# Post-norm decoder layer: one batch's output projection and the feed-forward weights placed in the attention of the other

## What was changed

Within a step of attention, PE now computes the projection between the scores and the values product. The Wo projection of batch 0 is computed in groups 9 and 10, its turning to rows in 11 and 12, and its sums, statistics, normalisation, sizes and quantisation on DVE in groups 11 to 15. The FFN weights are loaded ahead of that into SBUF that the values of batch 0 had held; ACT scales and rounds them in groups 13 and 15 (before: DVE, after attention), DVE clips them in groups 14 and 15, and half of them are transposed in group 15. The two Wo projections of batch 1 come after attention, one ahead of FFN tile 0 and one between tiles 0 and 1, and batch 1's token work is spread over tiles 1 and 2. The FFN's loops are unrolled on PE, ACT, DVE and SP.

```diff
@@ -341,21 +348,18 @@
...
-            sp.dma_start(b1_sb[:], b1.unsqueeze(0).broadcast_to([P, FF])).then_inc(ld_fb, 16)
-            sp.dma_start(b2_sb[:], b2.unsqueeze(0).broadcast_to([P, D])).then_inc(ld_fb, 16)
-            with sp.Fori(0, TT // 2) as it:
...
-                    dst = out.rearrange("b (i p) d -> (b i) p d", p=P)[ds(2 * it + j, 1)].rearrange("o p d -> p (o d)")
-                    sp.dma_start(dst, y_out[:, j]).then_inc(y_st[j], 16)
+                    sp.dma_start(b1_sb, b1.rearrange("(a f) -> a f", f=S).unsqueeze(0).broadcast_to([P, 2, S])).then_inc(ld_fb, 16)
+                    sp.dma_start(b2_sb, b2.unsqueeze(0).broadcast_to([P, D])).then_inc(ld_fb, 16)
+                if g == PAIRS + 5:
+                    sp.wait_ge(ot_pe, DK)
+                    sp.dma_start(wf_raw[:, 0].rearrange("p (a d) -> p a d", d=D), w1.rearrange("(a p) d -> p a d", p=P)).then_inc(ld_wf, 16)
+                    sp.dma_start(wf_raw[:, 1].rearrange("p (a f) -> p a f", f=FF), w2.rearrange("(a p) f -> p a f", p=P)).then_inc(ld_wf, 16)
+
+            for i in range(TT):
+                sp.wait_ge(y3_done, i + 1)
...
@@ -566,9 +583,39 @@
...
             def weight_sizes(n, k):
-                act.wait_ge(ld_wf, 16 * (1 + DK))
-                act.activation((ct_hi, ct_lo)[n][:, k, M:2 * M].rearrange("p (a f) -> p a f", f=S), wf_raw[n][:, 2 * k:2 * k + 2], ACT.Abs,
+                act.wait_ge(ld_wf, 32)
+                act.activation(wf_abs[:, 2 * n + k], wf_raw[:, n, FF * k:FF * (k + 1)], ACT.Abs,
                                accum_out=wsum[:, 2 * k + n:2 * k + n + 1]).then_inc(wq_abs, 1)
+
+            def weights_scaled(n):
+                act.wait_ge(wq_step, 2)
+                act.wait_ge(idb_done, 3)
+                act.activation(wf_raw[:, n], wf_raw[:, n], ACT.Identity, bias=round_at, scale=wscale[:, n:n + 1]).then_inc(wq_scaled, 1)
+
+            def weights_whole(n):
+                act.wait_ge(wq_clipped, n + 1)
+                act.activation(wf_q[:, n], wf_raw[:, n], ACT.Identity, bias=unround_at).then_inc(wq_done, 1)
...
+            def attended(b, o, bank):
+                act.wait_ge(ot_pe, DK * b + o + 1)
+                act.activation(o_t[:, o, S * b:S * (b + 1)], ps[:, bank], ACT.Identity, bias=bo_sb[:, o:o + 1]).then_inc(ot_done, 1)
...
@@ -600,75 +647,68 @@
...
-                if u >= LAST - 2:
-                    for k in range(2):
-                        weight_sizes(k, u - LAST + 2)
+                if (g, step) in ((9, 3), (10, 3)):
+                    attended(0, g - 9, 7)
+                if (g, step) == (11, 3):
+                    weight_sizes(0, 0)
+                    weight_sizes(0, 1)
+                if (g, step) == (12, 0):
+                    weight_sizes(1, 0)
+                    weight_sizes(1, 1)
+                if g == 13 and step >= 2:
+                    weights_scaled(step - 2)
+                if (g, step) == (14, 3):
+                    squares(0)
+                if g == 15 and step < 2:
+                    weights_whole(step)
+                if (g, step) == (15, 2):
+                    ff_weights(0)
+            ff_weights(1)
+            whole_tokens(0)
             inverse(GROUPS - 1)
+            ff_weights(2)
             result_upper(GROUPS - 1)
 
...
             tables(GELU_SET)
-            for o in range(DK):
-                attended(0, o)
-            attended(1, 0)
...
-            squares(0)
-            for n in range(2):
-                ff_weights(n)
-            attended(1, 1)
-            for n in range(2, 4):
-                ff_weights(n)
-            whole_tokens(0)
-            hidden(0, 0)
-            squares(1)
...
-            with act.Fori(0, TT // 2 - 1) as it:
-                for j in range(2):
-                    tile(2 * it + j, j)
-            for j in range(2):
-                tile(TT - 2 + j, j, 1 - j)
+
+            hidden(0)
+            ff_weights(3)
+            hidden_squares(0)
+            hidden(1)
+            attended(1, 0, 0)
+            for i in range(TT):
+                rounded(i)
+                if i + 1 < TT:
+                    hidden_squares(i + 1)
+                if i == 2:
+                    whole_tokens(1)
+                transposed(i)
+                if i + 2 < TT:
+                    hidden(i + 2)
+                if i == 0:
+                    attended(1, 1, 1)
+                if i == 1:
+                    squares(1)
...
@@ -908,18 +948,80 @@
...
-            def weights_scaled():
+            def weights_scale():
...
-                dve.wait_ge(wq_step, 2)
-                for n in range(2):
-                    dve.tensor_scalar(wf_raw[n], wf_raw[n], wscale[:, n:n + 1], ROUND, ALU.mult, ALU.add).then_inc(wq_step, 1)
+
+            def weights_clipped(n):
+                dve.wait_ge(wq_scaled, n + 1)
+                dve.tensor_scalar(wf_raw[:, n], wf_raw[:, n], ROUND - 1.0, ROUND + 1.0, ALU.max, ALU.min).then_inc(wq_clipped, 1)
+
+            def token_sums(b, tiles, banks):
+                for i in tiles:
+                    dve.wait_ge(y2_pe, i // 2 + 1)
+                    dve.tensor_tensor(x1[:, i], ps[:, banks[i // 2 % 2], (i % 2) * D:(i % 2 + 1) * D], x1[:, i], ALU.add).then_inc(ln2_step, 1)
...
             for u in range(LAST + 1):
                 g, step = divmod(u, STEPS)
                 clip(u)
+                if (g, step) == (13, 0):
+                    weights_scale()
...
@@ -942,88 +1044,54 @@
...
-                if step == 0 and g in (PAIRS + 1, PAIRS + 2):
-                    out_weights_lower(g - PAIRS - 1)
+                if g == PAIRS + 1 and step < DK:
+                    out_weights_lower(step)
+                if (g, step) in ((11, 3), (12, 3)):
+                    token_sums(0, range(2 * (g - 11), 2 * (g - 11) + 2), (7, 7))
+                if (g, step) in ((12, 1), (13, 1)):
+                    token_moments(0, range(2 * (g - 12), 2 * (g - 11)))
+                if (g, step) == (13, 2):
+                    token_variances(0)
+                if (g, step) == (13, 3):
+                    token_norms(0, range(0, 2))
+                if (g, step) == (14, 1):
+                    token_norms(0, range(2, 4))
+                if (g, step) == (14, 3):
+                    token_sizes(range(0, 2))
+                    weights_clipped(0)
+                if (g, step) == (15, 0):
+                    weights_clipped(1)
+                    token_sizes(range(2, 4))
+                if (g, step) == (15, 1):
+                    token_squares(0)
+                    token_scales(0)
+                if g == 15 and step >= 2:
+                    token_whole(0, range(2 * (step - 2), 2 * (step - 1)))
             add(LAST)
             fold(GROUPS - 1)
-            weights_scaled()
-            norm(GROUPS - 1)
-            result_lower(GROUPS - 1)
...
-            for n in range(2):
-                dve.wait_ge(wq_step, 3 + n)
-                dve.tensor_scalar(wf_raw[n], wf_raw[n], ROUND - 1.0, ROUND + 1.0, ALU.max, ALU.min).then_inc(wq_step, 1)
-            for n in range(2):
-                dve.wait_ge(wq_step, 5 + n)
-                dve.tensor_scalar(wf_q[:, n].rearrange("p (a f) -> p a f", f=S), wf_raw[n], ROUND, None, ALU.subtract).then_inc(wq_done, 1)
-            dve.memset(round_at, ROUND).then_inc(idb_done, 1)
...
-
-            def tile(i, j, first=False, ahead=2):
-                scale(i, j)
-                if ahead >= 1:
-                    sizes(i + 1, 1 - j)
-                whole(i, j)
-                if not first:
-                    outputs(i - 1, 1 - j)
-                if ahead >= 1:
-                    mean_square(i + 1, 1 - j)
-                if ahead == 2:
-                    dve.wait_ge(hq_step, 5 * i + 5)
-                    hidden(i + 2, j)
-                if not first:
-                    finish(i - 1, 1 - j)
-
-            hidden(1, 1)
-            tile(0, 0, True)
-            dve.wait_ge(y3_base, B)
-            with dve.Fori(0, TT // 2 - 2) as it:
-                for j in range(2):
-                    tile(2 * it + 1 + j, 1 - j)
-            for n in range(2, -1, -1):
-                tile(TT - 1 - n, 1 - n % 2, ahead=n)
-            outputs(TT - 1, 1)
-            finish(TT - 1, 1)
+            hidden(0)
+            norm(GROUPS - 1)
+            result_lower(GROUPS - 1)
+            hidden(1)
+            sizes(0)
+            mean_square(0)
+            for i in range(TT):
+                scale(i)
+                if i + 1 < TT:
+                    sizes(i + 1)
+                if i == 2:
+                    token_squares(1)
+                whole(i)
+                if i == 1:
+                    token_sums(1, range(BT, TT), (1, 6))
+                    token_moments(1, range(BT, TT))
+                    token_variances(1)
+                if i == 2:
+                    token_scales(1)
+                    token_whole(1, range(BT, TT))
+                if i:
+                    outputs(i - 1)
```

(246 more changed lines are left out.)

201 lines of the change are left out of this document (71 added, 130 removed).

## The program it belongs to

```python
# x: (2, 512, 256) f32, ctx: (2, 1024, 256) f32, mask: (2, 1024) bool
x = layernorm(x + mamba2(x, W_in, conv_w, conv_b, dt_bias, A_log, D, norm_w, W_out))

# cross attention, 16 heads of 64
q, (k, v) = heads(x @ Wq), heads(split(ctx @ Wkv))
sim  = clip(where(mask, (q @ k.T) * 64 ** -0.5, -big), -5, 5)
att  = softmax(sim) @ v                       # back to (2, 512, 1024)
x = layernorm(x + att @ Wo + bo)

# feed-forward with quantised tokens and ternary weights, F = 1024
def bitlinear(x, w, b):
    r = x * rsqrt(mean(x * x) + 1e-5)
    s = 127 / clip(max(abs(r)), 1e-5)
    xq = clip(round(r * s), -128, 127) / s
    t = 1 / clip(mean(abs(w)), 1e-5)
    wq = clip(round(w * t), -1, 1) / t
    return xq @ wq.T + b
x = layernorm(x + bitlinear(gelu(bitlinear(x, w1, b1)), w2, b2))
```

## Baseline

| | |
|---|---|
| median of 3 runs | 588.56 us (588.28 to 591.35) |
| profiled execution: its own time, its span | 589.75 us, 588.0 us |
| busy over the span | PE 520.7 us (89%), DVE 467.7 us (80%), ACT 338.1 us (57%), POOL 60.2 us (10%) |
| matmul clock granted, 200 to 400 us | 1.00 of full speed |
| matmul clock granted, 530 to 545 us | 0.50 to 0.54 |
| projection, normalisation, FFN (after 488 us) | about 100 us |

### Its profile

The page is one execution under the profiler, slowest core; times in us unless marked ns, Lnnn a source line. Parts: engine busy times, 40 slices in busy tenths (PEclk is TensorE's granted clock), DMA queues, the critical chain, the costliest instruction groups (busy, mean ns, idle before and its releaser), DMA issues.

```text
span 588.0 us, 7747 instructions
## 1 busy us (share of the span) xinstructions
PE 520.7 (89%) x2938; PEld 294.9 (50%) x2939; DVE 467.7 (80%) x614; ACT 338.1 (57%) x424; POOL 60.2 (10%) x65
## 2 busy tenths in 40 slices
PE   5798898997989999999999999999999997963563
PEld 3344676775864444544454445444544434741332
DVE  4696397875375888898889889998898899578994
ACT  1776766644035666566656666666566673164772
POOL 4000034244310000000000000000000000014111
PEclk9899899999898999999999999999999998995865
DMA  5316210002301000000000000040000001000000
GB/s 148 142 22 122 52 35 19 20 1 72 109 0 36 1 19 18 19 1 18 20 18 2 19 18 19 11 150 20 18 1 0 1 1 43 3 1 0 19 28 27
DMA packets 25652, 18.71 MB, mean 32 GB/s; under 512 B 3984, under 2 KB 24384, under 8 KB 25616
## 3 DMA queue, kind: packets, MB, share of 16 engines
q1 hardware_dynamic: 25616, 18.23, 11.0%
HBM read 16.58 MB, written 1.25 MB: 30 GB/s over the span
## 4 chain that ended last, share of the span: by engine, by line
PE 63%; DVE 16%; issue 10%; ACT 8%; POOL 1%; DMA 1%; POOLq 0%; ACTq 0%; DVEq 0%
PE ps L1321 15%; PE ps L1271 12%; PE ps L1309 9%; PE ps L1164 7%; PE ps L1359 4%; DVE e_buf L865 3%; PE ps L1253 3%; PE ps L1330 3%; PE ps L1120 2%; DVE r L892 2%; DVE r L890 2%; ACT r L579 2%; ACT r L577 1%; DVE att L898 1%; PE ps L1208 1%
## 5 line engine op out<-in xcount | busy, mean ns | idle before, releaser
L566 ACT ACTIVATE e_buf<-ps,m_bias 128x1024 f32<-128x1024 f32 x128 | 135.2, 1107 | 11.4 <-PE ps L1309 11.3
L1321 PE MATMUL ps<-e_buf,v_all 128*64 128x512 f32 x512 | 124.9, 609 | 3.2 <-DVE e_buf L865 1.7
L865 DVE TENSOR_SCALAR e_buf<-e_buf 128x2048 f32<-128x2048 f32 x64 | 78.0, 1218 | 6.9 <-ACT e_buf L566 6.8
L876 DVE TENSOR_TENSOR e_sum<-e_sum,e_buf 128x2048 f32<-128x2048 f32 x32 | 73.0, 2283 | 0.0
L1321 PEld LDWEIGHTS ps<-e_buf,v_all 128*64 128x64 f32 x512 | 32.5, 137 | 68.7 <-issue 56.0
L542 ACT ACTIVATE k_hi<-ps 128x512 fp32r<-128x512 f32 x32 | 19.2, 600 | 73.2 <-PE ps L1271 73.2
L1309 PE MATMUL ps<-q_hi,k_hi 64*128 64x512 f32 x256 | 57.9, 448 | 2.5 <-DVE xt_lo L816 1.9
L1309 PE MATMUL ps<-q_hi,k_lo 64*128 64x512 f32 x256 | 50.9, 394 | 0.0
L1309 PE MATMUL ps<-q_lo,k_hi 64*128 64x512 f32 x256 | 50.8, 393 | 0.0
L1309 PEld LDWEIGHTS ps<-q_hi,k_hi 64*128 64x128 f32 x256 | 24.2, 185 | 36.0 <-issue 32.1
L1120 PE MATMUL ps<-x_t,w_t 128*128 128x512 f32 x72 | 34.5, 624 | 4.5 <-ACT w_t L448 4.5
(11 more groups left out here) (216 smaller groups left out, 964.5 us busy)
## 6 DMA issues: line engine op xcount, KB each, us to landing
ctx_raw<-in_ctx_dram SPq DMA_DIRECT2D x8, 256.0 KB, 3.2
w_raw<-in_L_xattn_Wq_dram SPq DMA_DIRECT2D x16, 128.0 KB, 2.2
w_raw<-in_L_xattn_Wkv_dram SPq DMA_DIRECT2D x16, 128.0 KB, 2.3
x_in<-in_x_dram SPq DMA_DIRECT2D x1, 1024.0 KB, 5.5
w_rows<-in_L_attn_W_in_dram SPq DMA_DIRECT2D x2, 512.0 KB, 4.3
wv_raw<-in_L_xattn_Wkv_dram SPq DMA_DIRECT2D x1, 1024.0 KB, 10.3
cd_late<-ac_dram SPq DMA_DIRECT2D x4, 256.0 KB, 8.3
x<-in_x_dram SPq DMA_DIRECT2D x1, 1024.0 KB, 5.3
```

The lines of the kernel that those rows point to most:

```text
L566: act.activation(e_buf[:, u % SLOTS, t], ps[:, 2 * t:2 * t + 2], ACT.Exp, bias=m_bias[:, col:col + 1], scale=AD ** -0.5).then_inc(e_done, 1)
L865: dve.tensor_scalar(e, e, E_LO, E_HI, ALU.max, ALU.min).then_inc(clip_done, 1)
L876: dve.tensor_tensor(e_sum[:], e_sum[:], e_buf[:, u % SLOTS], ALU.add).then_inc(sum_done, 1)
L1321: mm = pe.matmul(ps[AD * h:AD * (h + 1), 4 + g % 2], v_all[:, JT * b + jt, p * P + AD * h:p * P + AD * (h + 1)], e_buf[:, u % SLOTS, t, h] ...
```

## Expected

PE bounds attention and DVE's chain the part after it: last sum at 488.1 + 12 + 7.5 - 2 = 505.6 us, then a tail of 99.9 - 17 + 3.5 = 86.4 us, giving 592 us, range 581 to 599 us.

## Measured

The kernel now needs 1.3% more time.

The changed kernel takes 596.96 us (median of 4 runs, 595.80 to 598.12) against 588.59 us for the kernel before, a ratio of 1.0132 with an interval of 1.0095 to 1.0168: 8.4 us, or 1.3%, slower. The profiled execution has a span of 596.4 us against 588.0 us.

The account below looks back on a forecast made before the run.

Parts of the forecast that it names:

- Work moved into attention is charged in full: Attention, PE busy: batch 0's two Wo projections, 5.5 us each, with the transposes lengthen attention by about 12 us.
- DVE has nothing left in the last two groups: Groups 14 and 15: weight clips, sizes, scales and quantisation land where DVE is full, adding about 7.5 us.
- Computing the projections ahead of the values saves up to 2 us: Attention steps: the new order saves waits of at most 2 us, as PE hardly waits.
- DVE's last sum would start at 505.6 us: End of attention: 488.1 us before, plus 12 and 7.5 for moved work, minus 2 for the order.
- From DVE's last sum to the end it would be 86.4 us: After attention: 99.9 us before, minus about 17 of DVE work moved away, plus 3.5 of waiting.
- The waits that it named: FFN tile 1 waits for 5.5 us of matmuls, DVE idle about 6 us, partly offset by batch 0's vanished waits.
- Low clock in batch 1's two projections: After attention: PE, idle more, may start batch 1's projections at a lower clock, costing 2 to 3 us.
- unrolling was said to leave a tile as it is: FFN: a tile takes 5.7 us, nearly all DVE work, and unrolling does not change that.
- The way to 584 us: Faster side: DVE's added work hides in groups 14 and 15, second projection overlaps tile 0, saving 8 us; faster-by-over-0.5% chance 0.25.

## Looking back

### Why the prediction was right, and where its terms were off

The forecast was 592 us (581 to 599), slower; the kernel takes 597.0 us instead of 588.6. The time lies in the range, but the loss of 8.4 us is more than twice the 3.4 us forecast, and most of the difference lies behind attention. The main cause was the predicted one: work was moved from a stretch in which it ran beside other engines' work into one in which PE, and later DVE, has no time to give. Attention got 20.7 us longer by the starts of DVE's folds, while the part behind it got only 10.1 us shorter.

**Work moved into attention is charged in full: right.** The forecast put 12 us on PE's part. The four groups that hold batch 0's projections and their turning grew by 13.5 us (5.1, 5.7, 1.1 and 1.6). With 42 of the 48 matmuls of batch 0's projections left out, the changed kernel took 588.2 us instead of 597.0 (8.7 us less); with the same matmuls left out of the kernel before, it took 583.6 instead of 588.9 (5.3 us less). Where they stood before, DVE was scaling and rounding the FFN weights beside them, so the 12.7 us that the chain of waits gave them overstated their price by a factor of two or more.

**DVE has nothing left in the last two groups: right.** The forecast was 7.5 us, and groups 13 to 15 grew by 7.0. Four more DVE passes over the FFN weights made the changed kernel 5.6 us slower (602.6 us), and the same four passes left the kernel before where it was (589.5 against 588.9 us), because there they filled a wait for PE. So the weights' DVE work was nearly free in its old place.

**Computing the projections ahead of the values saves up to 2 us: mis-sized, no gain can be told.** The order alone, put into the kernel before, took 590.0 us against 588.6, a ratio of 1.0018 (0.9995 to 1.0041). Its trace gains 0.7 us ahead of the first fold and 0.04 in each plain group, and loses 0.45 in the second group and 0.9 in the last.

**DVE's last sum would start at 505.6 us: right, at 506.65 us.** Partly by luck: the missing 2 us of the new order were mostly made up by the clock. In the kernel before, a stretch of low clock fell between attention's first scores and its first fold and cost 2.2 us there; in the changed kernel the clock was at full speed there and low for longer ahead of the scores, which started 0.7 us later.

**From DVE's last sum to the end it would be 86.4 us: 3.4 us too short, it took 89.75 us** (596.4 - 506.65; 99.9 before). The waits that it named came. Tile 1 waits behind batch 1's last projection, 7.8 us of DVE's time against 6 forecast. Low clock in batch 1's two projections was to cost 2 to 3 us; they took 5.72 and 6.62 us, where one took 5.47 before at full clock, so 1.4 us. With 21 of the last projection's 24 matmuls left out, the changed kernel took 592.8 us (4.2 us less), and the kernel before 587.0 (1.6 us less): a projection that had run beside batch 0's statistics lost its cover when these were moved away. The forecast left out two things. One is a clash of POOL and DVE: POOL's addition of b2 to batch 0's tokens now runs beside DVE's last fold, which took 3.25 us instead of 1.23. With POOL's addition placed later, the fold took 1.23 us and the kernel 594.6 us, 2.4 less. The other is that PE's sums behind the fold now meet a granted clock of 0.50 and take 1.97 us instead of 1.08, with the clash or without it. In the other direction, unrolling was said to leave a tile as it is, and a tile went from 5.72 to 5.46 us; no run tells whether the unrolling or the new order of the work did that.

**The way to 584 us did not come.** It needed DVE's added work to hide in groups 14 and 15, where 2 more passes in each made them 2.5 us longer, and the last projection to overlap tile 0.

The three prices that the runs measured, 3.4 us more for the first projections, 2.6 for the last, and 2.4 for the clash, add up to 8.4 us. Each is uncertain by 2 to 3 us, so the exact sum is chance. Counted in the traces from the first fold to the end, they are 6.3, 3.7 and 3.0 us, 13.0 together, where the changed kernel is 10.6 us longer (397.4 for 386.8). These are single traces, between which the clock differs too. So the rest, DVE's moved passes and the unrolling, either cancels or saved some 2 us; it was not run by itself.

### What to carry to other kernels

Before work is moved beside a busy stretch, ask twice: what runs beside it now, and what will be left without cover once it is gone. Here the chain of waits gave 12.7 us to a piece of which seven eighths cost 5.3 us; DVE's wait right behind it, 4.55 us, was the better price. For the last projection these were 5.5 us on the chain, 1.6 us measured and a wait of 0.79. Filling one engine's idle time only pays while that engine isn't the next limit: here DVE took batch 0's sums and moments into groups 11 to 13, which grew by no more than 1.6 us each with the transposes beside them, and had no time left in groups 14 and 15.

### What the hardware showed that was not expected

POOL and DVE held each other up over SBUF. In the changed kernel POOL's addition started at 506.90 us, during DVE's sum over two SBUF inputs, and took 4.23 us; the fold, which also has two SBUF inputs, started at 508.97 and ended at 512.22. Alone, POOL's addition took 2.34 us and the fold 1.23.

```profile
506.90 4.23 POOL L430 TENSOR_TENSOR x<-x,biases 128x1024 f32<-128x1024 f32 x1 [10.66 <-DVE xq L1014]
...
559.55 2.34 POOL L430 TENSOR_TENSOR x<-x,biases 128x1024 f32<-128x1024 f32 x1
```

Each lost about 2 us (1.9 and 2.0), one after the other: POOL as long as DVE's sum still ran, then DVE as long as POOL ran. The profile shows this as long passes, not as idle time. The Trainium skill, page "SBUF — State Buffer", section "Who interferes with whom", says that a DVE instruction with two SBUF inputs contends with a GpSimd instruction that reads SBUF, over a port pair that the two engines share, and that this pair is an exclusive lock. Here the trace agrees: POOL took 1.9 us longer beside DVE's sum, and the fold then 2.0 us longer beside POOL.

Where a stretch of low clock falls moves a time by 2 us. From 175 to 200 us the granted clock was 0.86 in the kernel before and 1.00 in the changed one; a values product in the first group took 3.54 us in the one and 1.94 in the other (PE's timeline, before, then after). From PE's first scores to the first fold the kernel before took 27.36 us, and 25.16 us in a run of it with batch 0's projections cut behind attention, where the granted clock was 1.00 from 175 to 200 us: the low clock cost 2.2 us.

```profile
178.95 3.54 PE L1321 MATMUL ps<-e_buf,v_all 128*64 128x512 f32 x8
```

```profile
181.34 1.94 PE L1405 MATMUL ps<-e_buf,v_all 128*64 128x512 f32 x8
```

Between 150 and 175 us it was the reverse, 0.97 and 0.87. So of the 2.9 us by which the changed kernel was faster from its first scores to its first fold (24.43 for 27.36), 2.2 are the clock's and 0.7 go with the new order. The Trainium skill, page "TensorE: Matmul & The Clock Gate", section "What's actually happening", gives the clock two levels, 1.2 and 2.4 GHz; the two times of the same product, 3.54 and 1.94 us, stand near that ratio.
